# Gate projections four tiles ahead, and two shared up-projection chunks between the last output projections

## What was changed

The gates of tiles 1 to 3 come first, and from there each gate runs four tiles ahead of its output, in four banks in place of two. The semaphore that says a gate's bank is free again starts at 4. The first two up-projection chunks of the shared expert, which followed the last output projection, stand between outputs 13, 14 and 15; each waits for the relu of the gates that had its banks.

```diff
-            ("w_ps", 0), ("w", 2), ("ynorm", 0), ("ygamma", 1), ("y", 0)))
+            ("w_ps", 0), ("w", 4), ("ynorm", 0), ("ygamma", 1), ("y", 0)))
...
-                        last = pe.matmul(bank[t % 2][:], part[:, k, tok], w[:, 0, k, :],
+                        last = pe.matmul(bank[t % 4][:], part[:, k, tok], w[:, 0, k, :],
...
-            for s in range(TILES + 1):
-                if inside(s + 1):
-                    gate_project(s + 1)
-                if inside(s - 1):
-                    out_project(s - 1)
-                if inside(s - 4) and s - 4 < TILES - LATE_ROWS:
-                    router_logits(s - 4)
-            pe.wait_ge(weights_loaded, 112 + 16 * 2)
-
+            AHEAD = 4
...
-            up_chunk(0)
-            up_chunk(1)
+            for t in range(1, AHEAD):
+                gate_project(t)
+            for t in range(TILES - 2):
+                out_project(t)
+                if inside(t + AHEAD):
+                    gate_project(t + AHEAD)
+                if inside(t - 3):
+                    router_logits(t - 3)
+            pe.wait_ge(weights_loaded, 112 + 16 * 2)
+            for q in range(2):
+                pe.wait_ge(g_w, done(g_w, TILES - 2 + q))
+                up_chunk(q)
+                out_project(TILES - 2 + q)
+                if TILES - 5 + q < TILES - LATE_ROWS:
+                    router_logits(TILES - 5 + q)
             for t in range(TILES - LATE_ROWS, TILES):
                 last = router_logits(t)
             last.then_inc(d_logits, 1)
...
-                act.activation(w_relu[:], bank[t % 2][:], ACT.Relu, scale=1.0 / WS).then_inc(g_w, 1)
+                act.activation(w_relu[:], bank[t % 4][:], ACT.Relu, scale=1.0 / WS).then_inc(g_w, 1)
```

## The computation

```python
# end of the retention layer
Y = (O - mu) / jnp.sqrt(var + GN_EPS) * gn_gamma + gn_beta
W = jax.nn.relu(x @ wg_w)                  # gate projection
x_next = x_res + W * Y @ wo_w              # output projection, residual
# mixture of experts on h = layernorm(x_next)
scores = jax.nn.softmax(h @ gate_w.T)      # router
topk_w, topk_idx = lax.top_k(scores, 2)
shared = (jax.nn.silu(h @ sw1.T) * (h @ sw2.T)) @ sw3.T
out = x_next + shared + sum_over_chosen_experts(...)
```

## Where the time went without the edit

| what | us |
|---|---|
| median of 3 runs | 900.46 (899.19 to 901.45) |
| profiled execution: its own time | 901.0 |
| profiled execution: span | 899.2 |
| TensorE matmul busy | 818.7 (91%) |
| VectorE busy | 465.5 (52%) |
| ScalarE busy | 300.4 (33%) |
| GpSimd busy | 250.5 (28%) |

### One profiled run, no edit

One profiled execution on the slowest core, in us unless ns is written; L12 is line 12 of the kernel. 1 busy time (PEld: TensorE's weight loads), 2 busy tenths in 40 slices (PEclk: granted clock), 3 DMA queues, 4 the chain that ended last, 5 costly groups with the idle time before them and its releaser, 6 DMA issues. The chain is left out here.

```text
span 899.2 us, 12666 instructions
## 1 busy us (share of the span) xinstructions
PE 818.7 (91%) x4191; PEld 432.8 (48%) x4191; DVE 465.5 (52%) x843; ACT 300.4 (33%) x466; POOL 250.5 (28%) x234
## 2 busy tenths in 40 slices
PE   4997899999999999999989989979939999999993
PEld 2654444444444444865434435534524555555551
DVE  3788688487778775633379887623311221111110
ACT  2654344355455454531022223111012333222221
POOL 1100000010011000000167751365104555555564
PEclk9999899999999999999989999989967999999997
DMA  9932121669889886690248787447997899999984
GB/s 306 381 112 102 36 83 36 216 204 273 214 253 248 237 245 225 213 340 1 99 93 183 180 182 219 175 180 217 356 377 115 124 139 124 140 130 128 135 122 56
DMA packets 190090, 161.82 MB, mean 180 GB/s; under 512 B 141265, under 2 KB 155345, under 8 KB 190034
## 3 DMA queue, kind: packets, MB, share of 16 engines
q1 hardware_dynamic: 172976, 129.31, 54.8%
q0 software_dynamic: 14944, 22.85, 13.3%
q10 hardware_dynamic: 2114, 8.92, 2.6%
HBM read 71.11 MB, written 57.35 MB: 143 GB/s over the span
## 5 line engine op out<-in xcount | busy, mean ns | idle before, releaser
L699 PE MATMUL bank<-xT,wq 128*128 128x512 f16 (+1 forms) x768 | 175.0, 382 | 2.6 <-DVE xT L1276 2.6
L614 POOL DMA_INDIRECT out<-xn,tail x78 | 121.1, 1553 | 122.7 <-DMA out<-xn,tail 38.6
L918 PE MATMUL bank<-experts,xgT 128*128 x468 | 142.2, 317 | 2.2 <-DMA xgT<-sorted_x 2.2
L919 PE MATMUL bank<-experts,xgT 128*128 x468 | 142.2, 317 | 0.0
L699 PEld LDWEIGHTS bank<-xT,wq 128*128 128x128 f16 x768 | 75.4, 98 | 95.1 <-DVE xT L1276 3.5
L1626 DVE SCALAR_TENSOR_TENSOR th<-bank,tg 128x352 f32<-128x352 f32 x39 | 20.5, 525 | 154.3 <-ACT tg L1168 154.3
L936 PE MATMUL bank<-experts,thT 128*128 x351 | 84.1, 386 | 16.2 <-DMA thT<-th_parts 15.1
L515 POOL TENSOR_SCALAR vareps<-meanvar 128x4 f32<-128x4 f32 x8 | 1.8, 228 | 294.0 <-DVE meanvar L1260 294.0
L712 PE MATMUL bank<-wq,fT_hi 128*128 128x512 f16 x192 | 72.8, 379 | 6.9 <-DVE fT_lo L1326 3.7
L712 PE MATMUL bank<-wq,fT_lo 128*128 128x512 f16 x192 | 72.8, 379 | 0.0
L863 PE MATMUL bank<-xT,sw_split 128*128 128x512 f16 (+1 forms) x288 | 65.5, 389 | 6.1 <-DVE hp L1499 6.1
(11 more groups left out here) (197 smaller groups left out, 1243.9 us busy)
## 6 DMA issues: line engine op xcount, KB each, us to landing
unit_f<-in_experts SPq DMA_DIRECT2D x36, 544.0 KB, 4.8
split_w<-unit_split SPq DMA_DIRECT2D x36, 544.0 KB, 3.7
sorted_x<-pad_row SPq DMA_DIRECT2D x3, 3341.0 KB, 25.6
raw<-in_ffn SPq DMA_DIRECT2D x12, 768.0 KB, 4.5
experts<-split_w ACTq DMA_DIRECT2D x4, 2176.0 KB, 26.1
experts<-split_w SPq DMA_DIRECT2D x16, 272.0 KB, 3.2
experts<-split_w SPq DMA_DIRECT2D x2, 2176.0 KB, 22.7
x_res<-in_x SPq DMA_DIRECT2D x8, 512.0 KB, 10.1
```

Source lines behind the costliest of these rows:

```text
L614: pool.indirect_dma_start(o, bass.IndirectOffsetOnAxis(tail[:, i, 0:1], 0), ty[:, i % YR, half[h]], None, compute_op=ALU.add,).then_inc(t_ ...
L699: last = pe.matmul(bank[at][:], wq[:, c, (t * KC + k) * P:(t * KC + k + 1) * P], part[:, k, bass.ds(g * GW, GW)], start=(k == 0 and part i ...
L918: pe.matmul(bank[2 * half][:, 0:HID], rows, experts[:, home, at:at + HID], start=first, stop=end)
L919: last = pe.matmul(bank[2 * half + 1][:, 0:HID], rows, experts[:, home, at + HID:at + 2 * HID], start=first, stop=end)
```

## Timing with the edit

Run time stayed within half a per cent, up by 0.45%.

The kernel with the change takes 903.1 us (median of 20 runs, 900.0 to 910.52), the kernel before in the same rounds 900.29 us (896.11 to 909.29, 20 runs). The ratio is 1.0045, with a 95% interval of 1.0028 to 1.0062: some 4 us slower (0.0045 x 900.29; 2.5 to 5.6 us by the interval). The medians themselves lie 2.8 us apart. The profiled execution took 903.11 us, with a span of 901.4 us.

What follows compares the result with a forecast made beforehand. The prediction took VectorE's routing, then the scatter until 597 us, then TensorE to bound the kernel. Routing 0.5 to 1.7 us later, with a part perhaps coming back, gave 901.2 us, between 898.4 and 904.0.

Steps and rivals of the forecast that it cites:

- TensorE's gaps: Before the first output projection (5.10 us idle) and last but one (2.97 us): gates and up-projection chunks fill them, without shortening what ends last.
- A quicker pace of the tiles: Elementwise work before the outputs: if early gates quicken it by 0.2 us a tile, routing comes 3 us sooner, 897.3 us.
- The last output 1 to 2 us late: Output 15, after both chunks: ends at 547 us, or 548 with the clock halved; VectorE takes it at 546.07 us before.
- the routing 0.5 to 1.7 us: VectorE's routing, from 555.13 us before: starts that much later; the row chain stays as long, less 0.38 us of waiting.
- the clock may, but need not, be halved at output 13: New idle time ahead of output 13 might halve TensorE's clock, ending the last output at 548 us instead of 547.
- TensorE as the limit after the scatter: From the scatter's end at 597 us to the kernel's end, TensorE was taken as the limit.
- a part would come back: At TensorE's wait for the scatter: reached later, with less rest, so part of the delay may return; no size given.

## Afterwards

### Why the prediction was wrong

**The main cause.** Up-projection chunk 1 (5.20 us) stands ahead of the output projection of the last tile, and that output is what the routing waits for. The last row of tokens becomes ready later, the routing, the scatter of the sorted rows and the first expert tiles with it. With chunk 1 alone put back after the last output the ratio went from 1.0045 (1.0028 to 1.0062) to 1.0 (0.9978 to 1.0023), though TensorE still idled 5.22 us ahead of the last router logits there. With both chunks back and the gates left four ahead it was 0.9993 (0.9966 to 1.002), so the earlier gates show no cost of their own.

**TensorE's gaps: right, and of no worth.** The prediction said that the change fills idle time of TensorE where TensorE isn't what ends last. Counted in the profiles, the wait ahead of the first output fell from 5.10 to 2.50 us. The pace of the tiles stayed with VectorE and GpSimd: from the first gate matmul to the output of tile 13 it took 85.0 us before (528.06 - 443.05) and 84.9 us after (528.44 - 443.56). A quicker pace of the tiles, which the prediction named as the strongest way to a faster kernel, did not come.

**The last output 1 to 2 us late, the routing 0.5 to 1.7 us: right in kind.** The prediction had the last output ready 1 to 2 us late for VectorE and the routing 0.5 to 1.7 us late. VectorE waited 0.72 us for the last output in the profile of the changed kernel, and 2.46 us in the profile of a kernel that differs from it only in two loads far behind this stage, where the clock was halved at the start of output 13. The routing started 0.34 and 2.11 us late, counted from the first gate matmul. That the clock may, but need not, be halved at output 13 held. One term was left out: after the idle time ahead of the router logits TensorE works at a granted clock of 0.50 (1.2 GHz of 2.4, 556 to 560 us; 1.00 there before), chunk 3 comes late too, VectorE waits 0.68 us for it in the midst of the routing, and the places start 0.99 us late, not 0.34. With chunk 1 put back TensorE fell to 0.50 as well (554 to 556 us) but was at 1.00 from 558 us, and VectorE waited neither for the last output nor for chunk 3; no run shows what each of the two waits costs alone.

**TensorE as the limit after the scatter: wrong, and this is the step that failed.** The prediction took TensorE as the limit from the scatter to the end, so that a late routing would cost its own length at most, and a part would come back since TensorE rests less ahead of the scatter. That part did come back: TensorE's idle time there fell from 6.07 to 3.17 us, its next 24 matmuls took 7.07 us in place of 7.74, and the shared expert was done 0.2 us sooner, counted from the first gate. But it was worth nothing, since TensorE then waits for the first turned hidden values of the expert tiles: the longest wait was 13.7 us before (and 2.2 us for sorted rows after it) and is 20.4 us now, and the second down-projection of the expert tiles came 1.78 us later. That start hangs on the end of the scatter and on the row turns and weight loads behind it, in a stretch where the DMA engines are full (busy share 1.02 before and 1.01 after, 630 to 670 us). The trace of the kernel before has this wait already; the prediction put it at nothing. That nothing hides the delay was tried alone: with 2.07 us put only ahead of the second half of the scatter the kernel took 1.0045 (1.0022 to 1.0068) of its time, with 1.95 us put only into the routing 1.0055 (1.0023 to 1.0087).

**The size: 0.7 us forecast (901.2 against 900.46), about 4 us measured** (2.5 to 5.6 by the interval). By the two trials of a delay alone the scatter's lateness costs about its own length or more: 2.0 to 6.1 us for the 2.07 us, 2.1 to 7.8 us for the 1.95 us. What more it costs isn't settled. One theory was that the loads of two experts overtake the turning of the first rows only after the change. Holding those loads back made the changed kernel faster (1.0012), but the kernel before as well (0.9973), and the two stayed 0.39% apart by the ratios (0.24% by the medians): the theory isn't borne out as an account of the whole difference. A part of it stays possible. TensorE's wait for the first turned hidden values was 18.5 to 21.3 us in the three profiles with a late scatter and free loads, 10.5 to 13.9 us in the four without a late scatter, and 12.5 us in the changed kernel with the loads held, although its routing was 2.11 us late. How often the clock halves ahead of output 13 in the runs of the changed kernel, and so how much of the 4 us is a longer delay and how much the crowded start makes of it, stays open; single profiles of that start differ by several us.

### What to carry to other kernels

Filler work may go into an engine's idle time without cost only as long as it ends before what waits behind it is needed; 5.2 us of filler ahead of the last output, where the idle time with chunk 1 put back was 0.65 us, made that output late for VectorE. To tell what a small delay costs, follow it to the next place where the engine waits, beyond the stage of the change: an engine that has work again is the limit only until its next wait for a DMA. And a delay put in by hand, alone, measures what a chain's time is worth, here about its own length or more.

### What the runs showed of the hardware that was not expected

Where two DMA queues had work at once, they took turns by packets and not by bytes. From 638 to 642 us the queue of SyncE (q1) and that of ScalarE (q10), first before the change, with large packets on both (packets, MB, share of 16 engines), then after it, where q1 still turns rows:

```profile
q1 hardware_dynamic: 192, 0.84, 51.6%
q10 hardware_dynamic: 192, 0.84, 51.3%
```

```profile
q10 hardware_dynamic: 350, 1.48, 92.1%
q1 hardware_dynamic: 352, 0.09, 9.9%
```

With about as many packets, q1 moves 0.84 MB in one and 0.09 MB in the other: a turn of small packets beside a weight load ran at the load's pace. The Trainium skill has the rule in "DMA: Bandwidth & Descriptors", section "Queues, rings and completion order": an engine goes round the queues that have work, one packet at a time. The counts of this trace (350 and 352) agree, if its packets are those of the page.

The second: idle gaps of nearly one length left TensorE at either clock. Ahead of output 13, matmuls after 2.68 us of idle time took 0.39 us and after 3.11 us 0.61 us; with both chunks put back they took 0.39 us after 2.76 us and, one output later, 0.61 us after 2.80 us. The length of the gap alone doesn't decide: in the kernel before with the loads of experts 4 and 5 held, the matmuls of output 14 went from 0.39 to 0.63 us after only 1.92 us of idle time. A cost that hangs on such a gap can differ between executions of the same code: with the code of this stage alike, the routing was 0.34 us late in one profile and 2.11 us in another.
